# Attention with Fourier mixing on eight cores: halved norm start, spectra loaded within the last pair, paced loads

### Which function is being tuned?

```python
def _gn(v, G=32, eps=1e-5): ...            # group norm over 32 channel groups
# layer 0: attention, 12 heads of 64, 48x48 tokens
qkv = (x.reshape(B, S, dim) @ qkv_w + qkv_b)
attn = jnp.einsum('bqc,bkc->bqk', q * scale, k)
rel_h = jnp.einsum('bhwc,hkc->bhwk', r_q, Rh)
rel_w = jnp.einsum('bhwc,wkc->bhwk', r_q, Rw)
attn = softmax(attn + rel_h[..., None] + rel_w[..., None, :])
x = x + (attn @ v) @ proj_w + proj_b       # of _gn(x)
# layer 1: Fourier mixing of _gn(x)
xf = jnp.fft.rfft2(x, axes=(1, 2), norm='ortho')
# two complex block layers (8 blocks of 96), gelu between, softshrink behind
out = jnp.fft.irfft2(xc, s=(H, W), axes=(1, 2), norm='ortho')
x = x + out
```

### Which lines change?

- Start: x and the first weights are loaded in two halves of three channel tiles. Statistics and norm are worked for each half, and the first six products do the first half of their terms in six PSUM banks ahead of the second half's statistics.
- Relative logits: 16 rows or columns at a time, one rounding and one subtraction for both heads of a pair.
- Pairs: the max pass's row logits and queries, which GpSimd loaded at once at a group's end, come one and three slots later.
- Last pair: ScalarE instead of SyncE loads the row logits. SyncE loads the constants of `mix` (slots 20 to 31) and the row spectra of the first three chunks (slots 56, 59, 76); the last 18 rows are loaded when all are stored, by SyncE and ScalarE.
- Row spectra have four buffers instead of two, so that the last tiles don't wait for a store.

```diff
+EARLY = 6
+HC = CT // 2
-RQ = 8
+RQ = 16
...
+EARLY_X = [(c, ct) for c in range(EARLY // 2) for ct in range(HC)]
+X_ORDER = EARLY_X + [(c, ct) for c in range(EARLY // 2) for ct in range(HC, CT)] + [
+    (c, ct) for c in range(EARLY // 2, QC) for ct in range(CT)]
...
+                group_sums(0)
+                for n in range(EARLY):
+                    if n < 2:
+                        pe.wait_ge(w_split, n + 1)
+                    product_part(n, range(HC), [])
+                group_sums(1)
                 for n, (i, c) in enumerate(PRODUCTS):
+                    if n < EARLY:
+                        product_part(n, range(HC, CT), []).then_inc(product, 1)
+                        continue
...
+                def product_part(n, cts, groups):
+
+                    i, c = PRODUCTS[n]
+                    k, count = 0, 3 * len(cts)
+                    for wp, xp in ((0, xh), (0, xl), (1, xh)):
+                        for ct in cts:
...
-                split_x(0)
+                for ct in range(HC):
+                    channel_stats(ct)
+                group_stats(0)
+                for c in range(EARLY // 2):
+                    split_x([at for at in EARLY_X if at[0] == c])
+                    channel_stats(HC + c)
+                group_stats(1)
+                split_x(later_x(0))
...
-                    for s in range(2):
-                        nc.scalar.activation(rel_split(o, g, s, 0), rel_logits(o, g, s), ACT.Copy).then_inc(rel_hi, 1)
-
-                normalise(0)
+                    nc.scalar.activation(rel_split(o, g, 0), rel_logits(o, g), ACT.Copy).then_inc(rel_hi, 1)
...
+PACE = (1, 3)
...
+                def load_paced(n, m):
+
+                    for g in range(UNITS // GU):
+                        half, j, s = g // (2 * KG), g % (2 * KG) // 2, g % 2
+                        if j + 1 < KG or (half == 1 and n + 1 == LAST):
+                            continue
+                        pair, then = (n + 1, 1) if half == 0 else (n + 2, 0)
+                        if min(GROUP_OVER[n][g] + PACE[0], SLOTS - 1) == m:
+                            shared.load_qa_rows(pool, pair, s, then, qa_loaded[s])
+                        if min(GROUP_OVER[n][g] + PACE[1], SLOTS - 1) == m:
+                            shared.load_qa_queries(pool, pair, s, then, qa_loaded[s])
...
+                        if n == LAST and t + KG < KT:
+                            for part in range(2):
+                                load_rows(act, n, c, t // KG + 1, t % KG, part, rows_loaded[t % KG])
...
-                        if i + 1 < KI:
+                        if i + 1 < KI and more:
                             for part in range(2):
                                 load_rows(sp, n, c, i + 1, j, part, rows_loaded[j])
+                        if not more:
+                            load_spectral(m)
...
+                def load_spectral(m):
+
+                    if CONST_SLOT <= m < CONST_SLOT + len(constants):
+                        sp.dma_start(*constants[m - CONST_SLOT]).then_inc(spectral.consts, 16)
+                    if m in PIECE_SLOT:
+
+                        tiles = PIECES[PIECE_SLOT.index(m)]
+                        for i in range(2):
+                            sp.wait_ge(f_stored[i], (tiles[-1] + 2 - i) // 2 * 16)
+                        load_rows_of(tiles)
...
+    def load_last_rows(self, eng, rowsD, r):
+
+        h = LAST_ROWS
+        for grp in range(KGROUPS):
+            ks = slice(grp * KC, (grp + 1) * KC)
+            eng.dma_start(self.rows[r * H + h.start:r * H + h.stop, ks], rowsD[0, h, r, ks]).then_inc(self.rows_last[grp], 16)
...
-                    if tile >= END_TILES[0] + 2:
-                        act.wait_ge(end_stored[tile % 2], (tile - END_TILES[0]) // 2 * 16)
-                    elif tile >= 2:
+                    if 2 <= tile < END_TILES[0] + 2:
                         act.wait_ge(f_stored[tile % 2], tile // 2 * 16)
...
-                for grp in range(KGROUPS):
-                    ks = slice(grp * KC, (grp + 1) * KC)
-                    for r in range(RI):
-                        sp.dma_start(rows[r * H:(r + 1) * H, ks], rows_view[r, :, ks]).then_inc(rows_loaded[grp], 16)
-                    if grp == 0:
-                        sp.dma_start(col[:], col_dft_d).then_inc(col_loaded, 16)
```

More of the change, by code:

```diff
@@ L105, in plan @@
     for n in range(NP):
[L106 to L109, removed]
         if n < LAST:
@@ L116, in plan @@
                     slots[n][m + 2][1].append(("turn", n + 1, u // UH))
+        for c in range(QC):
+            chunk = n * QC + c - 1
+            if chunk >= 0:
+                slots[n][c * KT + 2][1].append(("sum", chunk // QC, chunk % QC))
     for tile, m in TILE_SLOT.items():
@@ L154 @@
 SUM_MOVES = 6
+PIECES = [range(Q0[c] // TT, (Q0[c] + QN[c]) // TT) for c in range(QC - 2)]
+LAST_ROWS = slice(TR * (PIECES[-1][-1] + 1), H)
+PIECE_SLOT = (56, 59, 76)
+CONST_SLOT = 20
 TX = 4
@@ L181 @@
 VSLOTS3 = 2 * KT3
-RQ = 8
+RQ = 16
+RB = RQ // 2
 RG = H // RQ
@@ L239, with __init__, part, load_constants @@
 QL, KL = 12, 7
+class Spectral:
+    def __init__(self, nc, keep, space):
+        self.at = 6 * S
+        def part(partitions, *shape):
+            size = int(np.prod(shape))
+            names = " ".join("abcd"[:len(shape)])
+            view = space[0:partitions, self.at:self.at + size].rearrange(
+                f"p ({names}) -> p {names}", **dict(zip("abcd", shape)))
+            self.at += size
+            return view
+        self.col = part(RI * H, RI * H)
+        self.icol = part(2 * H, 3, 2 * H)
+        self.irow = part(TR * FR, TT)
+        self.w1 = part(BS, NB, 3, BS)
+        self.w2 = part(BS, NB, 2, 2 * BS).rearrange("p n r (a o) -> p n r a o", a=2)
+        self.b1 = part(BS, NB, RI)
+        self.b2 = part(2 * H, NB, RI, BS)
+        self.indb = part(BS, 2, GB)
+        self.indbT = part(GB, BS)
+        self.at = 0
+        self.xf = part(BS, NB, RI, KWF * H).rearrange("p n r (k h) -> p n r k h", h=H)
+        self.hid = part(BS, NB, RI, NF)
+        self.at = 6 * S + 2 * KG * QMAX + S
+        self.rows = part(RI * H, KWF, CO)
+        self.consts = keep.enter_context(nc.semaphore("spectral_consts"))
+        self.rows_loaded = keep.enter_context(nc.semaphore("spectral_rows_loaded"))
+        self.rows_last = [keep.enter_context(nc.semaphore(f"spectral_rows_last{g}")) for g in range(KGROUPS)]
+    def load_last_rows(self, eng, rowsD, r):
[3 more added lines that the diff above has]
+            eng.dma_start(self.rows[r * H + h.start:r * H + h.stop, ks], rowsD[0, h, r, ks]).then_inc(self.rows_last[grp], 16)
+    def load_constants(self, w1_d, b1_d, w2_d, b2_d, col_dft_d, icol_dft_d, irow_dft_d, indb_d, indbT_d):
+        return ((self.col, col_dft_d),
+                (self.w1[:, :, 0], w1_d[0].rearrange("n i o -> i n o")), (self.w1[:, :, 1], w1_d[1].rearrange("n i o -> i n o")),
+                (self.w2[:, :, 0, 0], w2_d[0].rearrange("n i o -> i n o")),
+                (self.w2[:, :, 0, 1], w2_d[1].rearrange("n i o -> i n o")),
+                (self.w2[:, :, 1, 1], w2_d[0].rearrange("n i o -> i n o")),
+                (self.indb, indb_d), (self.indbT, indbT_d), (self.b1, b1_d), (self.icol, icol_dft_d), (self.irow, irow_dft_d),
+                (self.b2.rearrange("p n r c -> p (n r c)"),
+                 b2_d.rearrange("(a c) -> a c", a=1).broadcast_to([2 * H, NB * RI * BS])))
@@ L242, with __init__ @@
 class Operands:
-    def __init__(self, nc, stack, qHL, kHL, vD, relH, relW, maxD):
+    def __init__(self, nc, stack, keep, qHL, kHL, vD, relH, relW, maxD):
         def sb(name, shape, dt=F32):
-            return stack.enter_context(nc.sbuf_tensor(name, shape, dt, side="left"))
+            return keep.enter_context(nc.sbuf_tensor(name, shape, dt, side="left"))
         def sem(name):
@@ L459, in k_buffer, with product_bank, rel_bank, rel_logits @@
             return k_products(n) % 2
+        def product_bank(n):
+            return psP[n] if n < 2 else psG[n // 2 - 1][:, n % 2] if n < EARLY else psP[n % 2]
         def row_groups(o, g):
             return o * RG + min(g, RG)
[L465 to L476, removed]
+        def rel_bank(n):
+            return psG[n % NGB][:, :, 0:RB * W]
+        def rel_logits(o, g):
+            bank = rel_bank(o * RGROUPS + g)
+            return bank if g < RG else bank.rearrange("p i (w h) -> p i w h", w=RB)
+        def rel_split(o, g, part):
             if g < RG:
-                return h_hl[rows, row_groups(o, g) % NHB, part]
+                return h_hl[:, row_groups(o, g) % NHB, part].rearrange("p (i q) -> p i q", i=2)
             first = (g - RG) * RQ
-            return w_hl[rows, part].rearrange("p (h w) -> p w h", w=W)[:, first:first + RQ]
+            return w_hl[:, part].rearrange("p (h i w) -> p i w h", i=W // RB, w=RB)[:, first // RB:first // RB + 2]
         def guest_bank(what):
@@ L537, in store_columns @@
```

(89 more changed lines are left out.)

192 lines of the change are left out of this document (100 added, 92 removed).

### Where does the old version spend its time?

The page is one execution under the profiler, slowest core; times in us unless marked ns, Lnnn a source line. Parts: engine busy times, 40 slices in busy tenths (PEclk is TensorE's granted clock), DMA queues, the critical chain, the costliest instruction groups (busy, mean ns, idle before and its releaser), DMA issues. The chain is left out here.

```text
span 1928.0 us, 29467 instructions; the slowest of 8 cores (1918.5 to 1928.0 us)
## 1 busy us (share of the span) xinstructions
PE 1825.0 (95%) x10734; PEld 1252.4 (65%) x10734; DVE 1480.0 (77%) x1785; ACT 769.8 (40%) x1471; POOL 224.6 (12%) x383
## 2 busy tenths in 40 slices
PE   2999999989989999999999999999999998999987
PEld 1888888889955565656555565656565564566657
DVE  5866766479869898899888898999899994666633
ACT  1555543100034344444444444444444444455431
POOL 0000000000011212121111221121211111111000
PEclk9999999999999999999999999999999999999988
DMA  6355566735456637354554446353735345332123
GB/s 187 109 167 174 165 209 184 192 91 143 104 125 133 140 92 162 100 122 96 120 128 113 109 102 168 79 131 82 165 104 125 83 100 147 97 85 61 39 55 114
DMA packets 194032, 236.24 MB, mean 123 GB/s; under 512 B 28945, under 2 KB 180137, under 8 KB 193649
## 3 DMA queue, kind: packets, MB, share of 16 engines
q1 hardware_dynamic: 163906, 192.54, 39.2%
q0 software_dynamic: 15104, 34.47, 7.6%
q10 hardware_dynamic: 14880, 7.35, 1.4%
HBM read 165.98 MB, written 68.27 MB: 121 GB/s over the span
## 5 line engine op out<-in xcount | busy, mean ns | idle before, releaser
L1498 ACT ACTIVATE attend_prob<-attend_s 128x480 f32<-128x480 f32 (+1 forms) x1080 | 540.6, 555 | 649.6 <-PE attend_s L1415 648.8
L1533 DVE TENSOR_REDUCE attend_part_max<-attend_guest 128x1 f32<-128x768 f32 x540 | 508.4, 951 | 111.2 <-PE attend_guest L1304 109.8
L1565 DVE TENSOR_TENSOR attend_prob_sum<-attend_prob_sum,attend_prob 128x960 f32<-128x960 f32 (+1 forms) x480 | 543.2, 1132 | 36.4 <-ACT attend_prob L1498 32.5
L1383 PE MATMUL attend_sum<-attend_prob,space 128*64 128x480 f32 (+1 forms) x2160 | 482.5, 568 | 0.0
L1414 PE MATMUL attend_s<-space 128*128 128x480 f32 (+1 forms) x1080 | 417.0, 386 | 34.9 <-DMA space<-row_logits_scratch 18.0
L1415 PE MATMUL attend_s<-space 113*128 113x480 f32 x864 | 331.3, 383 | 0.0
L1304 PEld LDWEIGHTS attend_guest<-ka,qa 128*128 128x128 f32 x1080 | 182.9, 189 | 183.0 <-issue 105.2
L1304 PE MATMUL attend_guest<-ka,qa 128*128 128x384 f32 x1080 | 299.0, 364 | 0.3 <-DVE attend_part_max L1533 0.2
L1383 PEld LDWEIGHTS attend_sum<-attend_prob,space 128*64 128x64 f32 x2160 | 134.0, 137 | 219.5 <-issue 134.5
L1414 PEld LDWEIGHTS attend_s<-space 128*128 128x128 f32 x1080 | 204.8, 190 | 107.9 <-issue 39.6
L675 PE MATMUL prepare_product<-space,prepare_w_split 128*128 128x480 f32 (+1 forms) x1080 | 251.0, 383 | 2.9 <-DVE space L852 2.9
(11 more groups left out here) (146 smaller groups left out, 1194.0 us busy)
## 6 DMA issues: line engine op xcount, KB each, us to landing
space<-row_logits_scratch SPq DMA_DIRECT2D x720, 30.0 KB
space<-k_split_scratch SPq DMA_DIRECT2D x108, 192.0 KB, 4.1
space<-q_split_scratch SPq DMA_DIRECT2D x48, 360.0 KB
q_split_scratch<-prepare_qk_split SPq DMA_DIRECT2D x24, 480.0 KB, 3.4
k_split_scratch<-prepare_qk_split SPq DMA_DIRECT2D x48, 240.0 KB, 3.1
space<-q_split_scratch SPq DMA_DIRECT2D x48, 240.0 KB
row_logits_scratch<-prepare_row_split SPq DMA_DIRECT2D x72, 144.0 KB, 3.4
column_logits_scratch<-prepare_column_split SPq DMA_DIRECT2D x36, 288.0 KB, 4.7
```

Of the source, the lines that this page charges most:

```text
L1383: mm = nc.tensor.matmul(psO[s * D:(s + 1) * D, 0:QN[c]], v[:, v_tile(t), s * D:(s + 1) * D], prob[:, (n * SLOTS + m) % NPB, s, 0:QN[c]], s ...
L1498: nc.scalar.activation(prob[:, (n * SLOTS + m) % NPB, s, 0:QN[c]], psS[(2 * m + s) % NSB][:, 0:QN[c]], ACT.Exp).then_inc(exped, 1)
L1533: nc.vector.tensor_reduce(part_max[:, half, t, j:j + 1], psG[g][:, :, 0:HN], mybir.AxisListType.XY, ALU.max).then_inc(guest_read, 1)
L1565: nc.vector.tensor_tensor(sums, sums, prob[:, buf, :, 0:QN[c]], ALU.add).then_inc(added, 1)
```

### What were the times without the change?

| what | before |
|---|---|
| median time (runs of 1929.66, 1936.3 and 2054.47) | 1936.3 us |
| the profiled execution | 1929.95 us |
| its span, core 3 | 1928.0 us |
| TensorE busy | 1825.0 us (95%) |
| VectorE busy | 1480.0 us (77%) |
| ScalarE busy | 769.8 us (40%) |
| TensorE's wait for the first statistics | 33.2 us |

### What was predicted before the run?

The prediction took VectorE to bound the start and TensorE the pairs; start +3, last pair -6, pacing -3 and end -3 made -9 us from about 1932. It predicted 1924 us, range 1909 to 1941.

### Faster or slower?

Faster: a run takes 0.62% less time than it did.

The changed kernel takes 1922.55 us in the median (1913.67 to 2075.77), the kernel before, run beside it, 1932.98 us (1927.56 to 2061.98). The ratio is 0.9938 with a 95% interval of 0.9917 to 0.9959: 0.6% faster, which is about 10 to 12 us. The profiled execution took 1921.05 us; its span, on core 1, is 1919.3 us. In some executions of both kernels the cores of one die run at a lower mean clock and take longer (up to 2075.77 us here); the ratios leave these out.

What follows compares the result with a forecast made beforehand.

Steps and rivals of the forecast that it cites:

- The start: From kernel begin to the last split: VectorE sets the pace and ends at 84.3 against 81.6, about 3 us lost.
- place ten starts at 55.7: At the start: early places and other statistics hold VectorE to 47.7, the second chain about 8 us more.
- The relative logits: Stage of q and k products: larger groups relieve engines that don't bound it; no gain in the sum.
- the larger groups relieve engines that don't bound that stage: Relative logits between q and k products: larger groups relieve only engines that don't set the pace; no time counted.
- The last pair: Last pair: about 10 us of TensorE's waits for row logits fall there; about 6 us less.
- Behind SyncE's waits for projections: Last pair: row-logit loads stood behind SyncE's waits for projections and no longer do; about 6 us less.
- The other side: Last pair: ScalarE issues 150 loads, 66 us more; if a third reaches TensorE it costs 22 us, about 1945 us.
- The pacing: Pairs: pacing the max-pass loads gives about 3 us less.
- The end: Start of mix: of TensorE's 8.1 us wait for the column stage about 3 go; last rows still pass through memory.

### Why the total came out and its sum did not

The kernel became 0.6% faster (0.9938, interval 0.9917 to 0.9959; 11.7 us in the mean of the cores). **The main cause is that TensorE is held up less after the start, at three places.** The last pair gave 4.7 us, because ScalarE's queue, no longer SyncE's, issues its row logits: with that alone put back on SyncE the last pair took 219.0 us instead of 213.1. About half of it is time that TensorE no longer stands, the other half a granted clock that no longer falls behind its waits in this pair. The relative logits in groups of 16 gave 4.0 us: with groups of 8 the stretch took 287.3 us again instead of 283.3. The end, with most loads of the mixing stage moved into the last pair, gave 3.2 us by the two traces; no run took this edit alone. Pair two gave as much as the last pair, 4.7 us, and its cause stays open; pair one, the values stage and pairs three to five took 5.3 us of it all back. The halved start, the largest edit, gave nothing: with it put back whole the kernel took 0.9945 of the time before, and in a second comparison 0.9940 against 0.9939.

The forecast was 1924 us, by a sum of -9 us from 1932 (which is 1923), and 1922.55 were measured. Point by point:

- **The start: forecast 3 us lost, measured 0.3 gained.** Right was that the sooner start of TensorE, 16 us, is worth nothing. The term was mis-sized at "place ten starts at 55.7" for VectorE's second round, the splits of x that wait for the second half's statistics (a place is one tile of x in one column chunk): it started at 51.99, as VectorE had these statistics at 45.4 instead of 47.7 and the chain of small steps from statistics to norm then held it 6.6 us instead of 8. Of the 3.7 us so won 1.1 were lost again: the round took 29.7 us where the forecast had 28.6, and its last split ended at 81.68 (forecast 84.3, before 81.58). TensorE's second round began with 16 products in 6.27 us, 0.39 us each, where the 36 after them took 0.235 each; ScalarE's copies of the products came late, and VectorE stood 2.0 us for one. The granted clock was 0.50 from 50 to 60 us, the lower level of 1.2 GHz, after TensorE had stood for the second statistics. The Trainium skill (TensorE: Matmul & The Clock Gate, section "What's actually happening") says that TensorE's clock follows how busy the engine was of late, with the two levels 1.2 and 2.4 GHz; the trace agrees, at 0.50 and 1.00. And VectorE wasn't the only limit: with most of the late statistics left out, it was ready for the second chain 7.4 us sooner, but the chain's first matmul, which stands behind the early products in TensorE's queue, came 3.4 us sooner and the tenth product 1.6 us.
- **The relative logits: forecast nothing, measured 4.0 us.** The step that failed is "the larger groups relieve engines that don't bound that stage". TensorE showed 286.9 us busy of 287.3 there, so VectorE looked free of charge. But a busy TensorE of the profile isn't one at its peak: after, it did the same work in 283.2 busy us at the same clock (0.999 and 1.000). With groups of 8 its weight loads stood 3.4 and 1.7 us for VectorE's splits, and with 16 for none of them. That fits, but the path from these waits to the 4.0 us is argued, and which part of the edit counts was not separated.
- **The last pair: forecast 6 us, measured 4.7.** Right was that the loads are better off SyncE's queue. But the term counted waits alone, and these fell by less: in the mean of the cores TensorE's idle time went from 8.5 to 6.2 us, 2.3 less, and the other 2.4 are busy time (209.4 to 206.9) at a higher granted clock (0.983 to 1.000), which the forecast didn't have. So the size came near partly by luck. "Behind SyncE's waits for projections" is shown for some waits, as one of 2.0 us on core 3, but not for the longest one, of 3.25 us: its load was issued without such a wait ahead of it and took 6.6 us to land among others. That wait, and more standing ahead and behind, took the clock down to 0.59 in the next 6 us; after the change none of the fifteen pieces of 6 us from 1592 to 1682 us shows less than 1.00.
- **The other side: forecast as a risk, 22 us.** ScalarE's 150 extra loads cost TensorE next to nothing: its waits for exponentials in the last pair are 0.5 us before on every core, and after 0.5 us on five cores and 1.2 to 1.5 us on the three others.
- **The pacing: forecast 3 us, measured none.** Without it pair one took 1.2 us less and pair two 0.2 us more. The step that failed is "pacing the max-pass loads: about 3 us less": no reason or row was given for it, and these runs show no time that GpSimd's bursts of loads cost TensorE.
- **The end: forecast 3 us, measured 3.2.** TensorE's wait at the start of the mixing stage went from 8.1 to 5.4 us; what is left is the last rows' way to memory and back.
- **Not foreseen:** pair one +2.2 us, pair two -4.7, and the values stage +2.2. In pair two the idle time fell from 4.5 to 2.2 us and the clock rose from 0.99 to 1.00. No one of five edits makes this: with the halved start, the groups of 16, ScalarE's loads, the pacing or the order of sum and max pass undone alone, pair two still took 207.4 to 208.4 us. What does stays open, as does the values stage.

So the total was close by luck, by errors that offset one another. Better than forecast were the start (3.3 us), the relative logits (4.0), pairs one and two (2.5 in all, from another cause than the pacing) and the end (0.2); worse were the pacing (3.0), the last pair (1.3), the values stage (2.2) and pairs three to five (0.9). That is 2.6 us better in all.

### What carries over to other kernels?

Starting the fast engine sooner on half of its work gains nothing if the other half comes no sooner: here VectorE's last split ended at 81.7 us as before, and TensorE's clock even fell in between. A load that feeds a slot belongs on a queue whose owner doesn't wait for something else ahead of it, and a wait of TensorE is to be priced with the matmuls behind it at the lower clock: here that was as much again. A move that helps need not help by the path foreseen, so look up when the load behind the longest wait was issued. And a TensorE shown as fully busy can still be held by the engine that frees its operands, so look at what the weight loads wait for.

### What did the runs show of the hardware that was not expected?

**A short wait can cost twice.** In the last pair of core 3 before, TensorE was busy for 2.14 of 6 us, and in the next 6 us it had 18 matmuls done at a clock of 0.59, where 27 at 1.00 were usual. After the change this core's waits in the last pair were 1.5 us and less, and none took the clock below 1.00; with the row logits put back on SyncE, two of 1.47 and 0.95 us close together did. The Trainium skill (TensorE: Matmul & The Clock Gate, section "HAM oscillation — how this bites in real kernels") tells of waits for DMA that throttle the engine so that the next work starts at the low level; the trace agrees, with 0.59 behind this wait and 0.50 behind those two.

**ScalarE issues loads while it computes.** From the changed kernel's last pair, core 3, ScalarE's timeline: two loads are issued in 0.30 and 0.44 us, beside two exponentials that follow each other without a gap.

```profile
1649.21 0.57 ACT L1656 ACTIVATE attend_prob<-attend_s 128x480 f32<-128x480 f32 x1 [0.93 <-PE attend_s L1575]
1649.65 0.30 ACTq L406 DMA_DIRECT2D space<-row_logits_scratch  x1
1649.67 0.57 ACT L1656 ACTIVATE attend_prob<-attend_s 128x480 f32<-128x480 f32 x1
1649.99 0.44 ACTq L406 DMA_DIRECT2D space<-row_logits_scratch  x1
```

**A granted clock of 0.81, on some cores and for a time.** In four profiled executions (the changed kernel with the row logits back on SyncE, with loads not paced, with most late statistics left out, with the sums ahead of the max pass) two to six cores ran at a granted 0.81 from 72 to 82 us on, for 148 to 167 us, which cost each 12 to 14 us between the tenth and the last product. Core 5 and then core 0 of the kernel without pacing (columns: us, TensorE busy, matmuls, clock, DMA share, GB/s):

```profile
120.00:150.00 30.00, 30.00 (x389) 0.81 0.51 153
...
120.00:150.00 30.00, 30.00 (x405) 1.00 0.66 196
```

The last two of these ran on a second chip. There, in a later comparison, the changed kernel and the one with the whole start had shorter stretches of it, 57 to 60 us and less, on cores 0 to 3, and the kernel before had lower mean clocks on these cores. The Trainium skill (TensorE: Matmul & The Clock Gate, Part 1, section "Seeing it yourself", its note on the peak-current limiter) says that a limiter on current takes a whole die to 13/16 of the clock (81.2%) once a third core of the die runs dense matmuls, and holds it there while the load lasts. The level agrees; the rest differs, and the measurement decides: it came on cores 0 and 1 alone in one run, it ended while TensorE was still fully busy, and most of the stages with all cores at work show 1.00. What brings it wasn't settled.
